# Output transposes ahead of all scores, queries copied before three exponents, and the rounding of x moved from ScalarE to GpSimd

**Trace summary.** The page is one execution under the profiler, slowest core; times in us unless marked ns, Lnnn a source line. Parts: engine busy times, 40 slices in busy tenths (PEclk is TensorE's granted clock), DMA queues, the critical chain, the costliest instruction groups (busy, mean ns, idle before and its releaser), DMA issues.

```text
span 3367.9 us, 179889 instructions
## 1 busy us (share of the span) xinstructions
PE 3043.9 (90%) x71952; PEld 2471.9 (73%) x71952; DVE 2823.9 (84%) x5988; ACT 2762.6 (82%) x8799; POOL 2253.7 (67%) x2481
## 2 busy tenths in 40 slices
PE   6799999999999999999999999999999999999984
PEld 4477777777777777777777777777777777777773
DVE  4688888888888888888888888888888888888874
ACT  3488888888888888888888888888888888888882
POOL 2376676767667776666777666677766676676661
PEclk9899999999999999999999999999999999999996
DMA  2022111112111212111122111122211122211110
GB/s 88 10 60 50 51 50 49 53 53 68 47 51 51 54 53 68 47 47 51 54 59 68 47 47 47 49 59 54 69 47 47 47 54 54 71 51 47 47 48 25
DMA packets 112922, 175.90 MB, mean 52 GB/s; under 512 B 27280, under 2 KB 33680, under 8 KB 112784
## 3 DMA queue, kind: packets, MB, share of 16 engines
q1 hardware_dynamic: 112784, 174.41, 19.2%
HBM read 21.22 MB, written 2.10 MB: 7 GB/s over the span
## 4 chain that ended last, share of the span: by engine, by line
PE 46%; ACT 37%; issue 12%; POOL 3%; DVE 1%; DMA 0%; ACTq 0%; SPq 0%; POOLq 0%; DVEq 0%
ACT pr L1000 19%; PE ps L686 9%; PE pu L697 5%; PE pt L722 5%; ACT qT L1010 5%; PE px L782 5%; PE pu L699 4%; PE pu L698 4%; ACT sq L990 3%; PE px L805 3%; PE ps L679 3%; ACT L1000 3%; PE px L722 3%; ACT gl L1018 2%; ACT kT L1010 1%
## 5 line engine op out<-in xcount | busy, mean ns | idle before, releaser
L581 POOL TENSOR_TENSOR rt<-rt,rn 128x512 f32<-128x512 f32 x768 | 777.4, 1043 | 272.0 <-DVE rn L1204 270.9
L1000 ACT ACTIVATE pr<-ps,mx 128x64 f32<-128x64 f32 x3072 | 916.6, 341 | 1.6 <-DVE mx L1210 0.4
L1000 ACT ACTIVATION_READ_ACCUMULATOR pr<-ps,mx 128x1 f32 x3072 | 722.7, 235 | 0.0
L571 POOL TENSOR_TENSOR rt<-rt,tmp 128x512 f32<-128x512 f32 x384 | 501.8, 1328 | 160.1 <-DVE tmp L1174 151.1
L1173 DVE TENSOR_TENSOR rt<-pu,tab 128x512 f32<-128x512 f32 x768 | 525.9, 685 | 97.5 <-ACT sq L990 93.3
L697 PE MATMUL pu<-w_hi,x_lo 128*128 128x512 f32 x1152 | 525.4, 456 | 12.7 <-POOL x_lo L508 7.3
L990 ACT ACTIVATE sq<-pu 128x512 f32<-128x512 f32 x768 | 448.0, 599 | 104.4 <-PE pu L699 79.1
L1174 DVE TENSOR_TENSOR tmp<-pu,tab 128x512 f32<-128x512 f32 x768 | 522.6, 681 | 0.0
L558 POOL TENSOR_TENSOR rt<-rt,tmp 128x512 f32<-128x512 f32 x384 | 480.4, 1272 | 5.0 <-DVE tmp L1174 5.0
L1181 DVE TENSOR_REDUCE ss<-sq 128x16 f32<-128x1024 f32 x384 | 465.4, 1212 | 3.0
L699 PE MATMUL pu<-w_hi,x_hi 128*128 128x512 f32 x1152 | 457.7, 397 | 0.0
(11 more groups left out here) (150 smaller groups left out, 6991.3 us busy)
## 6 DMA issues: line engine op xcount, KB each, us to landing
vw<-v SPq DMA_DIRECT2D x768, 64.0 KB
vw<-v SPq DMA_DIRECT2D x384, 128.0 KB
vwx<-v SPq DMA_DIRECT2D x384, 128.0 KB
w_in<-wqkv SPq DMA_DIRECT2D x20, 512.0 KB, 3.6
wo_s<-wo SPq DMA_DIRECT2D x6, 512.0 KB, 3.5
w_s<-w SPq DMA_DIRECT2D x7, 341.0 KB, 4.3
out<-x SPq DMA_DIRECT2D x8, 256.0 KB, 2.3
w_b<-w SPq DMA_DIRECT2D x6, 192.5 KB, 2.4
```

The source lines that it names most:

```text
L581: pool.tensor_tensor(r, r, per_head(rn[:, j % 2, c, :]), ALU.mult).then_inc(norm_done, 1)
L1000: e = act.activation(pr[:, j % 2, c, par, :], ps[:, par, c * SLOTS:(c + 1) * SLOTS], ACT.Exp, bias=mx[:, j % 2, par, c:c + 1], accum_out=r ...
```

**Old kernel.**

| what | value |
|---|---|
| median of three runs | 3374.27 us (3373.03 to 3374.85) |
| profiled execution, and its span | 3369.72 us, 3367.9 us |
| TensorE matmul busy | 3043.9 us, 90% |
| VectorE busy | 2823.9 us, 84% |
| ScalarE busy | 2762.6 us, 82% |
| GpSimd busy | 2253.7 us, 67% |
| granted TensorE clock, mean | 0.98 |
| the chain that ended last | TensorE 46%, ScalarE 37%, issue 12%, GpSimd 3%, VectorE 1% |

**Task.**

```python
def attn_layer(x, Wqkv, qs, ksc, Wo):
    q, k, v = split(x @ Wqkv)               # 16 heads of 64
    q, k = l2norm(q) * qs, l2norm(k) * ksc
    q, k = rotary(q), rotary(k)             # with a scale per position
    out = local_attention(q, k, v)          # windows of 32, this one and the one before
    return out @ Wo
def ffn_layer(x, g, bln, W1, b1, W2, b2):
    xn = layernorm(x) * g + bln
    a, gate = split(xn @ W1 + b1)
    return a * gelu(gate) @ W2 + b2
for i in range(6):
    x = attn_layer(shift_tokens(x), ...) + x
    x = ffn_layer(shift_tokens(x), ...) + x
```

**Change tried.** On TensorE, the transposes of the output now come first in a step, then all scores, then the transposes of the probabilities; before, the scores were in two halves around the transposes. On ScalarE, the gates of an odd step come behind two exponents of the first half of the heads (before: four), and the copy of the queries comes ahead of the last three exponents of the second half (before: behind them). The rounding of x to `x_hi` leaves ScalarE, where it began each step, and is done by GpSimd right ahead of the subtraction that makes `x_lo`, behind waits for the projection of the values that last read that slot and for the stream.

```diff
             def split_x(slot, t, pos):
                 at = slice(slot * P, (slot + 1) * P)
+                pool.tensor_copy(x_hi[:, at], xs_all[:, bass.ds(pos, P)]).then_inc(xt_ready, 1)
                 pool.wait_ge(xt_ready, t + 1)
+                apart(pool)
                 pool.tensor_tensor(x_lo[:, at], xs_all[:, bass.ds(pos, P)], x_hi[:, at].bitcast(F32), ALU.subtract)\
                     .then_inc(x_split, 1)
...
                 if has[0]:
+                    if has[1]:
+                        pool.wait_ge(vu_done, t * 2)
+                    if j % 2 == 1:
+                        pool.wait_ge(x_ready, g * 4 + j + 3)
+                    apart(pool)
                     split_x(1 - j % 2, t + 1, sequence(g + (j + 1) // NT, 0) + (j + 1) % NT * P)
...
+            pool.wait_ge(x_ready, 4)
             split_x(0, 0, 0)
...
-                if has[2]:
-                    score(at[2], t - 2, part, start, LOW)
                 if has[4]:
                     turn_output(t - 4, has[2])
+                if has[2]:
+                    score(at[2], t - 2, part, start, range(PAIRS))
                 if has[3]:
                     turn_probabilities(at[3], t - 3, part)
-                if has[2]:
-                    score(at[2], t - 2, part, start, HIGH)
...
-                if has[0] or j == 0:
-                    if j % 2 == 0:
-                        act.wait_ge(x_ready, g * 4 + j + 2)
-                    stage(j % 2, sequence(g, 0) + j * P)
...
-                    exponents(at[2], t - 2, 0, range(4) if gated else range(PAIRS))
+                    exponents(at[2], t - 2, 0, range(2) if gated else range(PAIRS))
                 if gated:
                     for c in range(FC):
                         gate(f, c)
                 if gated and has[2]:
-                    exponents(at[2], t - 2, 0, range(4, 5))
+                    exponents(at[2], t - 2, 0, range(2, 3))
...
                 if gated and has[2]:
-                    exponents(at[2], t - 2, 0, range(5, PAIRS))
+                    exponents(at[2], t - 2, 0, range(3, PAIRS))
                 if has[2]:
-                    exponents(at[2], t - 2, 1)
+                    exponents(at[2], t - 2, 1, range(5))
                 if has[1]:
                     turned(at[1], t - 1, (2, 3))
+                if has[2]:
+                    exponents(at[2], t - 2, 1, range(5, PAIRS))
```

More of the change, by code:

```diff
@@ L979, in _ @@
             first_steps(act, first_step)
-            def stage(slot, at):
-                act.activation(x_hi[:, slot * P:(slot + 1) * P], xs_all[:, bass.ds(at, P)], ACT.Copy).then_inc(xt_ready, 1)
             def square(j, t, part, cs):
```

**Estimate beforehand.** The prediction took the boundary after an odd tile to be a gapless chain of waits through ScalarE, then TensorE. Saving 0.65 us there in each of 96 pairs gives 62 us, less a few: 3316 us, range 3272 to 3360.

**After the run.** The edit hardly moved the run time (-0.31%).

| what | before | after |
|---|---|---|
| median, the two kernels on the same chip (10 runs each) | 3372.31 us (3368.98 to 3374.85) | 3360.27 us (3357.62 to 3366.82) |
| ratio, 95% interval | | 0.9969 (0.996 to 0.9978) |
| profiled execution, span | 3367.9 us | 3359.5 us |
| TensorE matmul / VectorE / ScalarE / GpSimd busy | 3043.9 / 2823.9 / 2762.6 / 2253.7 us | 3041.4 / 2801.2 / 2717.7 / 2309.1 us |
| granted TensorE clock, mean | 0.98 | 0.98 |

The kernel is faster by 0.31%, 12 us, where 58 us were forecast; the time lies just above the range. A step here is counted from the start of a tile's first square on ScalarE to that of the next tile's; 88 even and 88 odd steps of each trace. Odd steps include those with the weights of a new layer, so their median is given too.

The account below looks back on a forecast made before the run.

Parts of the forecast that it names:

- Behind odd steps the output transposes leave the chain, 0.65 us: At the boundary after an odd tile, TensorE's output transposes run under ScalarE's last three exponents (0.89 us), saving about 0.65 us.
- The gates' earlier place: On ScalarE in odd tiles, the gates come 0.59 us earlier, so the query copy ends earlier than 1514.73.
- Behind even steps the gain is 0, at most a few tenths: After an even tile, VectorE's late output keeps the transposes from starting earlier; the next projection starts about when it did.
- The rounding that leaves ScalarE gives nothing by itself: The rounding on ScalarE, about 0.4 us a tile, stood in front of an idle stretch, so moving it gains nothing.
- A second GpSimd operation may stall VectorE by 0.3 us in even steps: GpSimd's added rounding, like its subtraction, may slow a coinciding VectorE instruction, adding 0.3 us to the tight even tile.
- 62 us less a few, 3316 us: Whole kernel: 96 pairs times 0.65 us saved behind odd tiles gives 62 us, less a few, so 3316 us.

**Why the prediction missed: most of the gain of odd steps was given back in even ones.**

**The main cause.** A step is counted here from a tile's first square on ScalarE to the next tile's. In the mean, the changed kernel gained 0.43 us in an odd step (0.48 in the usual one), where its output transposes run under three exponents, and lost 0.31 us in an even step, where they wait for VectorE's normalised output and hold up the scores. With 96 pairs that is 96 x (0.43 - 0.31) = 12 us, and 12 us were measured (3372.31 to 3360.27 us). The usual even steps, two kinds by turns, lost 0.17 and 0.32 us; six at or near the start of a layer lost 0.5 to 1.8 us each, and why these lost more stays open. The loss was shown by taking the wait away: with VectorE normalising the output before a 0.5 us instruction instead of after it, the even step fell from 15.60 to 15.20 us and the kernel took 3327.41 us (ratio to the kernel before 0.9855, against 0.9969). With the new orders behind odd steps only, even steps were 15.27 us, as before, and the kernel took 3336.67 us.

Point by point:

- *Behind odd steps the output transposes leave the chain, 0.65 us.* The mechanism was right, the size too large. From the start of the scores to that of the next projection 3.25 us became 2.64, so 0.61 us left. But the scores did not start when they had: they now follow the last exponent (12.72 us into the step) by 0.35 us, where they followed the query copy (12.74) by 0.24, so they started at 13.07 instead of 12.98, 0.09 us later. And the squares now start right behind the copy of the probabilities, 1.03 us after the projection's start instead of 1.00. That leaves about 0.48 us. The gates' earlier place had no part in it that shows: the last exponent and the query copy are done together at 12.72 us, 12.74 before. No run moved the gates alone.
- *Behind even steps the gain is 0, at most a few tenths.* This step failed. The prediction saw that VectorE's output ends there after the query copy (1530.24 against 1530.11 us) and that the scores queue behind the transposes, yet summed this to no loss. Counted from the step's first square, in the kind of even step whose output ends later, the scores used to start at 10.92 us, 0.04 us behind the query copy. Now the transposes start at 11.24, 0.10 us behind an output that ends at 11.14 as ever, and the scores at 11.89. That is 0.97 us later: 0.22 us until the output ends (11.14 - 10.92), 0.10 us until the transposes start, 0.65 us of transposes. The stretch from the scores to the projection shrank by only 0.68 us (3.35 to 2.67), so the projection comes 0.29 us later. The one even step that the prediction read was of the milder kind, in which the output ends 0.15 us earlier (11.02 us before, 10.99 after), and the 0.10 us until the transposes start were left out of its sum; in that kind the step grew from 15.27 to 15.45 us.
- *The rounding that leaves ScalarE gives nothing by itself.* Right: the kernel before with that part alone kept its time (ratio 0.9999, 0.9989 to 1.0009), and the new orders without it took 3362.45 us (0.9957, 0.994 to 0.9974), as with it.
- *A second GpSimd operation may stall VectorE by 0.3 us in even steps.* It did the reverse. The mean of a short VectorE instruction that had stood beside GpSimd's subtraction fell from 280 to 202 ns, and VectorE was busy for 2801.2 us instead of 2823.9.
- *62 us less a few, 3316 us.* With both steps as measured the same sum gives 96 x (0.43 - 0.31) = 12 us. Without the loss of the even step it would have been 96 x 0.43 = 41 us.

The share of each engine could not show this. VectorE's share in the chain that ended last is 1% before and after, though it sets the start of the transposes in every even step: the 0.56 us ahead of them are booked as issue, with no releaser.

**What to carry to other kernels.**

Moving a piece of work to the front of an engine's order puts all of its waits in front of everything behind it. Before the move, list each thing it waits for, with the time at which that ends in each kind of step, and set the latest of them against the start of the work that will now queue behind it; where the steps differ by parity, the order may differ too. It can pay more to make the late input earlier: with VectorE's output put first the kernel took 3327.41 us, with the old order kept behind even steps 3336.67. A tie of a tenth of a microsecond is no tie when a wait is added to it, so read several steps of the kind, not one.

**What was not expected of the hardware.**

GpSimd's rounding and subtraction, put earlier, made VectorE faster. Groups of VectorE's instructions by line, before (line, operation, tiles, count, then busy us and mean ns of one):

```profile
L1196 DVE TENSOR_SCALAR ss<-ss 128x32 f32<-128x32 f32 x192 | 53.7, 280 | 6.7
L1200 DVE SCALAR_TENSOR_TENSOR nt<-nt 128x32 f32<-128x32 f32 x192 | 48.9, 255 | 6.5
```

The same groups of the kernel after:

```profile
L1196 DVE TENSOR_SCALAR ss<-ss 128x32 f32<-128x32 f32 x192 | 38.8, 202 | 6.7
L1200 DVE SCALAR_TENSOR_TENSOR nt<-nt 128x32 f32<-128x32 f32 x192 | 37.0, 193 | 6.5
```

Before, the subtraction started beside those short instructions (1531.39 and 1531.40 us in one even step), and one of them took 0.48 instead of 0.18 us. After, the subtraction runs beside the sum of squares (L1181), and the rounding beside that and the end of the output; the sum of squares takes 1.21 us either way. VectorE after, at the boundary where the subtraction ran from 1532.47 to 1532.92 us:

```profile
1532.10 1.21 DVE L1181 TENSOR_REDUCE ss<-sq 128x16 f32<-128x1024 f32 x1
1533.34 0.18 DVE L1196 TENSOR_SCALAR ss<-ss 128x32 f32<-128x32 f32 x1
```

With the rounding put back on ScalarE in the changed kernel the first mean was 263 ns, and in the kernel before with only the rounding moved to GpSimd 190 ns, so it goes with where the operations fall in time. The Trainium skill, page "SBUF — State Buffer", section "Who interferes with whom", says that VectorE and GpSimd share one pair of ports, that where both want it the one that issues first holds it for its whole instruction, and that a tensor_reduce on trn2 never contends for it. The unchanged 1.21 us of the reduction agrees with that. The 22.7 us less of VectorE's busy time bought nothing, since the time of the kernel with the rounding alone did not move.

With VectorE's output put ahead of the low half of the normed stream, every other even step took 15.32 us, where the rest took 15.01. There the output ends 0.15 us later and the stretch from the scores to the projection is 2.86 instead of 2.70 us; why the scores are slower in those steps stays open.
